# Stage two of a decoder block: where the late queries are made, and when GpSimd adds them up

## The edit

Jobs are made at other places. Late queries a period, from the one ahead of period 0 on: before 2, 3, 3, 3, 3, 2, 0; after 2, 2, 2, 3, 3, 3, 1. On GpSimd the sum of the job at place 1 stood at the end of a group's loop, ahead of the scatters; now three scatters stand ahead of it, and three behind. The second reload of spilled rows of x (2 MB, for jobs 12 to 15) is issued two groups into the stage instead of one.

```diff
-LATE_AT = {(-1, 0): [0], (-1, 1): [1], (0, 0): [2], (0, 1): [3], (0, 2): [4], (1, 0): [5], (1, 1): [6],
-           (1, 2): [7], (2, 0): [8], (2, 1): [9], (2, 2): [10], (3, 0): [11], (3, 1): [12], (3, 2): [13],
-           (4, 0): [14], (4, 1): [15]}
+LATE_AT = {(-1, 0): [0], (-1, 1): [1], (0, 0): [2], (0, 1): [3], (1, 0): [4], (1, 1): [5], (2, 0): [6],
+           (2, 1): [7], (2, 2): [8], (3, 0): [9], (3, 1): [10], (3, 2): [11], (4, 0): [12], (4, 1): [13],
+           (4, 2): [14], (5, 0): [15]}
+
+RELOAD_AT = [0, 2]
...
-                    if g == q:
+                    if g == RELOAD_AT[q]:
...
                 if g >= 1:
-                    scatter(g - 1, range(0, TI * TOPK - 2))
+
+                    scatter(g - 1, range(0, TI * TOPK // 2 - 1))
+                    late_q(late(g - 1, 1))
+                    scatter(g - 1, range(TI * TOPK // 2 - 1, TI * TOPK - 2))
                 late_q(late(g - 1, 2))
...
                 if g == SOON:
                     gather_soon()
-                late_q(late(g, 1))
             scatter(GROUPS - 1, range(TI * TOPK // 2, TI * TOPK))
```

## The computation

```python
Q = elu(layernorm(x) @ Wq + bq) + 1            # 8 heads of 64
out = Q @ KV / (Q @ K.sum(1) + eps)            # linear attention, added to x
scores = (layernorm(x1) @ Wxq + b) @ k.T / sqrt(512)
attn = softmax((scores - mean) / (std + 1e-8)) # 77 columns
x2 = x1 + tile(attn @ v) @ Wout + bout
top_v, top_i = top_k(layernorm(x2) @ Wg.T, 2)  # then a slot for each row in its experts
```

## The kernel as it stood

| what | value |
|---|---|
| time, median of 3 runs | 1502.33 us (1500.69 to 1502.77) |
| the profiled execution's own time | 1491.59 us |
| its span | 1489.5 us |
| TensorE matmul busy | 1432.6 us, 96% |
| VectorE, ScalarE, GpSimd busy | 44%, 41%, 26% |
| stage two's eight periods | from 311 us to 480 us of the span |

### Its profile

The page is one execution under the profiler, slowest core; times in us unless marked ns, Lnnn a source line. Parts: engine busy times, 40 slices in busy tenths (PEclk is TensorE's granted clock), DMA queues, the critical chain, the costliest instruction groups (busy, mean ns, idle before and its releaser), DMA issues.

```text
span 1489.5 us, 22294 instructions
## 1 busy us (share of the span) xinstructions
PE 1432.6 (96%) x7496; PEld 1212.7 (81%) x7497; DVE 654.9 (44%) x1451; ACT 615.4 (41%) x1036; POOL 381.4 (26%) x374
## 2 busy tenths in 40 slices
PE   6999999999977979999999999999999999999997
PEld 5768887788865878888989888899889888898886
DVE  7535666568887553211633521155323331253111
ACT  5534554358766543222523521255423422253222
POOL 4202232227665522102103111021202112021111
PEclk9999999999996999999999999999999999999999
DMA  9310221218557565112523422155414322052112
GB/s 205 66 56 29 85 96 46 85 59 227 128 127 214 141 186 142 14 28 29 154 85 84 113 86 41 14 155 172 116 44 106 84 85 42 7 142 63 20 36 28
DMA packets 82211, 135.58 MB, mean 91 GB/s; under 512 B 32594, under 2 KB 32722, under 8 KB 81140
## 3 DMA queue, kind: packets, MB, share of 16 engines
q1 hardware_dynamic: 64532, 97.67, 23.1%
q0 software_dynamic: 17632, 37.30, 12.9%
HBM read 94.42 MB, written 40.53 MB: 91 GB/s over the span
## 4 chain that ended last, share of the span: by engine, by line
PE 86%; DVE 4%; POOL 3%; ACT 3%; issue 3%; DMA 2%; SPq 0%; DVEq 0%; POOLq 0%; ACTq 0%
PE pg L1060 16%; PE pg L1061 16%; PE pg L1062 16%; PE pj L1060 9%; PE pj L1062 9%; PE pj L1061 9%; PE pt L1462 2%; PE pg L1327 1%; PE pj L1299 1%; PE pg L1265 1%; POOL slot_table L641 1%; PE pt L1081 1%; DMA out_rows<-ost,etab 1%; PE pt L1211 1%; POOL qT L613 1%
## 5 line engine op out<-in xcount | busy, mean ns | idle before, releaser
L1060 PE MATMUL pg<-xe_hi,w_hi 128*128 128x512 f32 (+2 forms) x1152 | 402.6, 349 | 10.2 <-issue 7.0
L1061 PE MATMUL pg<-xe_lo,w_hi 128*128 128x512 f32 (+2 forms) x1152 | 401.8, 349 | 0.0
L1062 PE MATMUL pg<-xe_hi,w_lo 128*128 128x512 f32 (+2 forms) x1152 | 401.8, 349 | 0.0
L2012 DVE TENSOR_TENSOR hp<-gl,pg 128x512 f32<-128x512 f32 x136 | 93.5, 687 | 576.9 <-ACT gl L1031 573.0
L741 POOL DMA_INDIRECT out_rows<-ost,etab x62 | 98.5, 1589 | 731.5 <-ACT ost L1015 358.3
L1060 PEld LDWEIGHTS pg<-xe_hi,w_hi 128*128 128x128 f32 x1152 | 219.4, 190 | 36.0 <-issue 7.2
L1061 PEld LDWEIGHTS pg<-xe_lo,w_hi 128*128 128x128 f32 x1152 | 219.4, 190 | 25.0
L1062 PEld LDWEIGHTS pg<-xe_hi,w_lo 128*128 128x128 f32 x1152 | 219.3, 190 | 24.9
L1031 ACT ACTIVATE gl<-pg 128x512 f32<-128x512 f32 x136 | 81.3, 598 | 368.5 <-PE pg L1062 364.0
L1060 PE MATMUL pj<-w_hi,hg_hi 128*128 128x512 f32 x448 | 177.1, 395 | 0.0
L1062 PE MATMUL pj<-w_hi,hg_lo 128*128 128x512 f32 x448 | 174.5, 390 | 0.0
(11 more groups left out here) (267 smaller groups left out, 2048.0 us busy)
## 6 DMA issues: line engine op xcount, KB each, us to landing
stage<-w SPq DMA_DIRECT2D x96, 512.0 KB
xr<-x SPq DMA_DIRECT2D x8, 1024.0 KB, 8.3
out_rows<-xr SPq DMA_DIRECT2D x8, 1024.0 KB, 7.0
x_rows<-xn SPq DMA_DIRECT2D x8, 1024.0 KB
x_in<-x SPq DMA_DIRECT2D x7, 1024.0 KB, 5.4
x_rows<-zrow POOLq DMA_DIRECT2D x1, 2304.0 KB
late_xT<-xT_hi SPq DMA_DIRECT2D x2, 1024.0 KB, 3.9
late_xT<-xT_lo SPq DMA_DIRECT2D x2, 1024.0 KB, 6.0
```

The costliest lines, as they stand in the source:

```text
L1060: nc.tensor.matmul(o, lh, rh, start=start, stop=False)
L1061: nc.tensor.matmul(o, lh, rl, start=False, stop=False)
L1062: return nc.tensor.matmul(o, ll, rh, start=False, stop=stop)
L2012: v.tensor_tensor(hp[j % 2][:], gl[j % 2][:], pg[:, 2 + j % 2, :], ALU.mult).then_inc(s_hp, 1)
```

## Forecast, written ahead of the run

TensorE was taken to bound periods with three late queries, another chain the rest at some 21.6 us. Sum: 1502.3 - 1.1 - 1.1 + 1.1 + 0.2 - 0.5, about 1501.0 us, between 1498.8 and 1503.2.

## On the chip

Change in run time: -0.31%.

The changed kernel took 1495.35 us, median of 20 runs (1491.87 to 1500.33), beside 1501.2 us (20 runs, 1497.13 to 1505.71) for the kernel before on the same chip: a ratio on record of 0.9969, with a 95% interval from 0.9959 to 0.9979, so about 4.7 us less (3.2 to 6.2; the two medians by themselves lie 5.9 us apart). A second set of runs gave 0.9956 (0.9941 to 0.9972).

What follows compares the result with a forecast made beforehand.

Steps and rivals of the forecast that it cites:

- another chain: Stage two: scores, VectorE statistics, GpSimd spread and ScalarE exponentials set a floor of some 21.6 us a period.
- The moved jobs: Late queries in stage two: periods 0 and 1 about 1.1 us less each, period 4 1.1 more, period 5 0.2 more.
- a wait of 3.87 us: GpSimd, ahead of the sum in a period: the reordering removes this wait, as the scatters' numbers are ready by then.
- It gives back 0.5 us: GpSimd's reordering: at most 0.3 us in a period that TensorE doesn't fill, 0.5 us over four or so such periods.
- The strongest way to the other side: Period 5's job, ahead of values and scores, delays its chain nearly 3 us: near 1504 us; chance of slower 0.04.
- The later reload of spilled rows: Second reload, issued later in stage two: it has most of a period to land; no time was counted for it.

Runs made afterwards that it cites:

- the new places alone: The changed kernel with GpSimd's old order, keeping the late queries' new places and the later reload: 1492.83 us, ratio 0.9997 to the kernel before.
- The new order alone: The kernel before with three scatters ahead of GpSimd's sum and three behind, late queries and reload at the old places: 1490.56 us, ratio 0.9977.

## Afterwards

### Why the prediction was wrong

The forecast was 1501.0 us (its terms add up to 1500.9) and no difference of over 0.2%; the kernel takes 1495.35 us, 0.31% less by the ratio of 0.9969. **The main cause: GpSimd's last scatter of a group goes out earlier, and so it has landed when VectorE wants to overwrite the numbers that it scatters.** VectorE packs a group's slot numbers and gates into one buffer, GpSimd scatters them from there, and the packing of the next group has to wait until the scatters have landed. In the four traced executions of the kernel before it waited for that in two or three groups of each; in both traces of the changed kernel it never did. The first such pair in the first trace of before (its last scatter, and the packing behind it), and the same two of the changed kernel:

```profile
346.05 0.96 POOL L641 DMA_INDIRECT slot_table<-pack,dest  x1 [0.30 <-issue]
...
354.59 0.17 DVE L1876 TENSOR_TENSOR dest<-slot,trash 128x8 uint32<-128x8 f32 x1 [0.83 <-DMA slot_table<-pack,dest]
```
```profile
340.68 0.96 POOL L643 DMA_INDIRECT slot_table<-pack,dest  x1 [0.30 <-issue]
...
350.77 0.17 DVE L1880 TENSOR_TENSOR dest<-slot,trash 128x8 uint32<-128x8 f32 x1
```

From the start of the last scatter to the moment at which VectorE was ready to pack there are 7.71 us before (354.59 - 0.83 - 346.05) and 10.09 us after. With that wait alone taken away, by a second buffer for the packed numbers and with GpSimd's order and the late queries' places as before, the kernel took 1495.55 us against 1501.84, ratio 0.9961 (0.9946 to 0.9977); on the same chip the whole change had 0.9956 (0.9941 to 0.9972), so that is the whole gain within the noise. With two more scatters behind the new order, which also keep GpSimd busy some 2.5 us longer, the wait came back, 5.9 us in all, and the ratio was 1.0036 (1.0022 to 1.0051).

- *A period with three late queries is full, one with fewer is held at some 21.6 us by another chain.* Right: periods 0 and 1 with two queries took 21.11 and 21.63 us after the change, 22.38 and 22.68 before; period 4 with three took 22.69, with two 21.57.
- *The moved jobs bring -1.1, -1.1, +1.1 and +0.2 us.* Their sizes came out in the trace of the changed kernel as -1.27, -1.05, +1.12 and -0.11, but period 6, which the sum left out, took 0.95 us more (0.10 us more in the second trace). In the one trace of the new places alone period 1 took 22.76 us, no less than before; whether that is GpSimd's old order or this execution is not shown. That kernel's ratio of 0.9997 (0.9984 to 1.0011) agrees with a small gain and doesn't show one.
- *The new order on GpSimd removes a wait of 3.87 us, as the scatters' numbers are ready by then.* Only in part: the numbers come later than GpSimd is free, and the changed kernel waits for them six times in stage two, 10.7 us in all.
- *It gives back 0.5 us, since only the start of the scores' spread hangs on it.* This is the step that failed. The spread did move by no more than was counted, 0.2 us in period 4. But GpSimd's late end was followed along this one of its outputs only; the other, the scatters, was taken to end where they are issued. The packing of the next group, however, waits for their landing, and VectorE, TensorE and the whole next period stand behind the packing. The new order alone brought a ratio of 0.9977 (0.9961 to 0.9993), 3.4 us (1.0 to 5.8) where 0.5 was counted. The wait stood in the first trace of before, 0.83 and 0.18 us, too short there to lengthen a period.
- *The rows of one trace were taken for the kernel.* That execution took 1491.59 us, where the median is 1501.2. Two traced executions of 1500.81 and 1501.24 us have 176.32 and 176.41 us from the first turn of exponentials to the first expert matmul, against 168.68 in the first, which is most of their difference of 9.2 and 9.7 us; the changed kernel's two traces have 168.54 and 167.69. In the 20 runs the whole range moved, from 1497.13 to 1505.71 us before to 1491.87 to 1500.33 after. No execution of before was traced on that chip or on that of the second buffer, as far as is recorded, so how often and how long it waits there is not shown.
- *The strongest way to the other side, the job in period 5 pushing its chain back by nearly 3 us.* It fell: 21.64 us with the job, 21.75 without. The later reload of spilled rows ends none of TensorE's waits in the trace either.

Why a wait of 2.5 us costs more than twice that is seen in the period behind the packing of period 1, in the four traces of before. A full period takes 22.68 us.

| packing waited, us | the period behind it, us |
|---|---|
| 0.83 | 22.68 |
| 1.38 | 23.05 |
| 2.47 | 28.47 |
| 2.82 | 28.81 |

Under a microsecond is hidden by work that TensorE has queued. Beyond that TensorE stands idle, and with 2.63 us of idle its granted clock fell to half for the matmuls behind it, 0.50 between 360 and 364 us of that execution, so that they ran late as well. The window of that period is 28.40 us long, beside 22.70 for a full one. Of the 5.7 us between them 2.5 are idle time of TensorE and 3.2 a longer busy time for as many matmuls, about what the 6.7 us at half the clock, from 358.2 to 364.9 us, make. What the wait would cost without the fall of the clock was not tried, nor what makes the landing take longer in some executions than in others.

### What to carry to other kernels

A buffer that feeds a DMA is free when the DMA has landed, not when it is issued: for each engine that was made faster or slower, follow the completion of every transfer it issues to whoever waits to overwrite its source (here the waits were 0.18 to 2.82 us). Before a trace is used as the kernel's picture, set its own time beside the median: a wait that is short in a good execution may be what makes the others bad. A second buffer of 96 bytes in each partition did here as much as all the reordering, by ratios of 0.9961 and 0.9956 on one chip.

### What the runs showed of the hardware

- Small scatters land late. The last of a group's eight, 128 rows of 8 bytes each, landed 8.0 to 10.5 us after its start where the packing waited for it in the four traces of before: the wait ended 8.5 us (346.05 to 354.59) behind the start in the first trace and 10.2 us (344.30 to 354.47) in that of 1500.81 us, while other transfers, a store of 1 MB among them, kept the DMA engines busy for 0.87 and 0.88 of these two stretches. The Trainium skill, DMA: Bandwidth & Descriptors, section "Anatomy of one DMA — SWDGE (gpsimd) path", puts the fixed cost of a DMA at about 2.0 us; these runs show four to five times that for small ones in other traffic, and here the measurement decides.
- A sum of two tiles on GpSimd stretches an addition on VectorE beside it from 0.69 to 1.75 us. The Trainium skill, GPSIMD Engine Reference, says in its table of specifications that GpSimd's SBUF interfaces are shared with VectorE, with contention for VectorE's instructions in a 2-port mode or with two SBUF inputs; the trace agrees for this addition, which has two. A small addition with one input took 1.23 us beside such a sum, and 0.17 without. Yet with the stretched addition left in place and the packing's wait gone the kernel had the whole gain.
